# Reading the four score banks of an attention unit in one step instead of two

## The chip, the cores and the metric

The kernel runs on one core of a Trainium2 chip. The metric is the device time of one execution in microseconds. Before the change the median of three runs is 931.47 us (931.13 to 932.67).

## The reference, cut to what matters

Cross attention with a second, masked softmax over eight extra keys. For each of 4 batches there are 2048 query rows of width 640, 20 heads of 32 features, 120 text keys and 8 image-prompt keys.

```
q     = x @ w_q                                  # per head: 32 features
text  = softmax(q k^T / sqrt(32)) v              # 120 keys
mask  = 0 or -10000, from four boxes per batch   # 8 keys: 4 dummy, 4 boxes
ip    = softmax(q k_ip^T / sqrt(32) + mask) v_ip
out   = (text + ip) @ w_out + b_out + x
```

## The kernel before, in words

A setup phase (about the first 85 us, `keys_and_values`) makes keys, values and the mask. Then `attention` works on 16 tiles of 512 query rows (4 row tiles of 128). Each tile has 5 groups of 4 heads. One tile and one group make a unit; there are 80 units. Matrices are split in a high and a low part, so a product takes three matmuls.

A loop index i runs from 0 to 87, and every engine walks through it in its own queue, in an order written out by hand. In iteration i TensorE does: `project(i)`, 15 matmuls into q_bank; `output(i-8)`, 15 matmuls into o_bank; `value(i-3)`, 32 small matmuls of probabilities and values into pv_bank; `score(i)`, 48 small matmuls into s_bank. s_bank is four PSUM banks, one for each head, with 4 x 128 scores in each (120 text, 8 extra, for four row tiles). `score(i)` waits until all exponentials of unit i-1 have read s_bank (`exp_done`).

ScalarE, in iteration i: `exps(i-1, 0)` and `exps(i-1, 1)`, the exponentials of heads 0 and 1, four instructions each (L535); `q_high(i)` (L527); `exps` of heads 2 and 3; `ip_exps(i-1)` (L545); `split_x`, which makes x_hi for the next tile (L522): none in the first iteration of a tile, one in each of the next three, two in the fifth; `att_high(i-3)` (L551), which reads pv_bank.

VectorE, in iteration i: `read_scores(i-1, 0)` and `read_scores(i-1, 1)`, each a negated maximum over 120 scores (L581, tile top) and the add of the mask to the 8 extra ones (L583, tile ip_s) for two heads; `ip_max` (L589); `turn(i-2, 0)`, a transpose (L607); `q_low(i)` (L613); `turn(i-2, 1)`; `finish(i-8)` (L626); `reciprocals(i-1)` (L595, L599); `att_low(i-3)` (L618). The next iteration's reading of the scores stands behind `att_low` in this queue.

GpSimd scales the probabilities (L661, L666), shifts the extra scores (L653) and makes x_lo (L672). SyncE issues the DMAs, among them eight for each unit that bring the transposed blocks to by_key.

The semaphore `scores_read` counts the halves read: the exponentials of heads 0 and 1 wait for the first half, those of heads 2 and 3 for the second.

Of the kernel before, what the change touches and what calls it, by code (L numbers as in the profile page):

```python
# [9 lines left out]
ALU = mybir.AluOpType  # L10
ACT = mybir.ActivationFunctionType
AX_X = mybir.AxisListType.X

P = 128
B, S, D, C = 4, 2048, 640, 1024
HEADS, DH = 20, 32
KEYS, TEXT, IP = 128, 120, 8
BOXES = 4
W = 512
J = P // DH  # L20
G = HEADS // J
RT = W // P
# [12 lines left out]
def wait(engine, sem, value):  # L35

    if value > 0:
        engine.wait_ge(sem, value)
# [253 lines left out]
def attention(nc, ctx, sb, sem, xT, outT, wq_hi, wq_lo, wo_hi, wo_lo, bias, mask, keys_d, v_d):  # L292
# [18 lines left out]
    top = sb("top", [P, 2, J, RT])  # L311
    sums = sb("sums", [P, 2, RT * J])
    shares = sb("shares", [P, 2, 2, RT * J])
    ip_s = sb("ip_s", [P, J, RT, IP])
# [4 lines left out]
    def psum(name, shape):  # L319
        return ctx.enter_context(nc.psum_tensor(name, shape, F32))  # L320
# [3 lines left out]
    s_bank = psum("s_bank", [P, J, W])  # L324
# [10 lines left out]
    q_mm, x_used, score_mm, pv_mm, out_mm = sem("q_mm"), sem("x_used"), sem("score_mm"), sem("pv_mm"), sem("out_mm")  # L335
    q_hi_done, x_hi_done, att_hi_done = sem("q_hi_done"), sem("x_hi_done"), sem("att_hi_done")
    exp_done, ip_exp_done = sem("exp_done"), sem("ip_exp_done")
    q_lo_done, x_lo_done, att_lo_done = sem("q_lo_done"), sem("x_lo_done"), sem("att_lo_done")
    top_done, scores_read, ip_top_done, ip_sub_done = sem("top_done"), sem("scores_read"), sem("ip_top_done"), sem("ip_sub_done")
# [8 lines left out]
    def by_half(row):  # L348

        return row.rearrange("p (r a x) -> p a r x", r=RT, a=2)  # L350
# [4 lines left out]
    def is_unit(u):  # L355
        return 0 <= u < UNITS
# [8 lines left out]
    with nc.Block() as block:  # L365
# [145 lines left out]
        @block.scalar  # L511
        def _(act):
            def split_x(c):
                act.wait_ge(x_loaded[c % 2], 16 * (c // 2 + 1))
                if c >= XRING:

                    old = c - XRING
                    if old % G < G - 1:
                        act.wait_ge(x_used, (G - 1) * (old // G) + old % G + 1)
                    else:  # L520
                        act.wait_ge(q_mm, G * (old // G) + G)
                nc.scalar.activation(x_hi[:, c % XRING, :], x_raw[:, c % 2, :], ACT.Copy).then_inc(x_hi_done, 1)  # L522

            def q_high(u):
                act.wait_ge(q_mm, u + 1)
                wait(act, score_mm, u)
                nc.scalar.activation(q_hi[:, :], q_bank[:, :], ACT.Copy).then_inc(q_hi_done, 1)  # L527

            def exps(u, j):
                act.wait_ge(scores_read, 2 * u + j // 2 + 1)  # L530
                if j % 2 == 0:
                    wait(act, turned, 2 * (u - 2) + j // 2 + 1)
                for rt in range(RT):
                    at = rt * KEYS
                    last = nc.scalar.activation(probs[:, u % 2, j, rt, 0:TEXT], s_bank[:, j, at:at + TEXT], ACT.Exp,  # L535
                                                bias=top[:, u % 2, j, rt:rt + 1],
                                                accum_out=sums[:, 0, j * RT + rt:j * RT + rt + 1])
                last.then_inc(exp_done, 1)

            def ip_exps(u):  # L540
                act.wait_ge(ip_sub_done, u + 1)
                if u:

                    act.wait_ge(scaled, 3 * (u - 1) + 1)
                nc.scalar.activation(ip_e[:, :, :], ip_x[:, :, :], ACT.Exp).then_inc(ip_exp_done, 1)  # L545

            def att_high(u):
                t, g = divmod(u, G)
                act.wait_ge(pv_mm, u + 1)
                wait(act, out_mm, G * (t - 1))  # L550
                nc.scalar.activation(by_half(att_hi[:, t % 2, g, :]), by_row_tile(pv_bank), ACT.Copy).then_inc(att_hi_done, 1)  # L551

            for c in range(G):
                split_x(c)
            for i in range(LAST):
                s = i - SCORED
                if is_unit(s):
                    exps(s, 0)
                    exps(s, 1)
                if is_unit(i):  # L560
                    q_high(i)
                if is_unit(s):
                    exps(s, 2)
                    exps(s, 3)
                    ip_exps(s)
                for c in split_at(i):
                    split_x(c)
                if is_unit(i - VALUED):
                    att_high(i - VALUED)

        @block.vector
        def _(dve):
            def read_scores(u, half):
                heads = slice(2 * half, 2 * half + 2)
                bank = s_bank[:, heads, :].rearrange("p j (r n) -> p j r n", r=RT)
                if half == 0:
                    dve.wait_ge(score_mm, u + 1)

                    wait(dve, exp_done, J * (u - 1))
                    wait(dve, ip_sub_done, u)  # L580
                nc.vector.tensor_reduce(top[:, u % 2, heads, :], bank[:, :, :, 0:TEXT], AX_X, ALU.max, negate=True)  # L581
                row = (u // G) * RT
                nc.vector.tensor_tensor(ip_s[:, heads, :, :], bank[:, :, :, TEXT:],  # L583
                                        mask[:, row:row + RT, :].unsqueeze(1).to_broadcast([P, 2, RT, IP]),
                                        ALU.add).then_inc(scores_read, 1)

            def ip_max(u):
                dve.wait_ge(scores_read, 2 * u + 2)
                nc.vector.tensor_reduce(ip_top[:, :], ip_s[:, :, :, :].rearrange("p j r n -> p (j r) n"),  # L589
                                        AX_X, ALU.max).then_inc(ip_top_done, 1)  # L590

            def reciprocals(u):
                dve.wait_ge(ip_exp_done, u + 1)
                wait(dve, shares_done, u)
                nc.vector.tensor_reduce(sums[:, 1, :], ip_e[:, :, :], AX_X, ALU.add).then_inc(ip_sum_done, 1)  # L595
                dve.wait_ge(ip_sum_done, u + 1)
                dve.wait_ge(exp_done, J * u + J)
                wait(dve, scaled, 3 * (u - 1))
                nc.vector.reciprocal(shares[:, u % 2, :, :], sums[:, :, :]).then_inc(shares_done, 1)  # L599

            def turn(u, half):
                slot = u % 2
                dve.wait_ge(scaled, 3 * u + 2 + half)
                if half == 0:
                    wait(dve, by_key_loaded[slot], 16 * PERM * (u // 2))
                at = slice(2 * RT * half, 2 * RT * (half + 1))
                nc.vector.transpose(blocks[:, slot, :, :, at, :].rearrange("p l h i q -> p i (l h) q"),  # L607
                                    probs[:, slot, 2 * half:2 * half + 2, :, :].rearrange("p j r (n q) -> p (j r) n q", q=Q)
                                    ).then_inc(turned, 1)

            def q_low(u):
                dve.wait_ge(q_hi_done, u + 1)
                nc.vector.tensor_tensor(q_lo[:, :], q_bank[:, :], q_hi[:, :].bitcast(F32), ALU.subtract).then_inc(q_lo_done, 1)  # L613

            def att_low(u):
                t, g = divmod(u, G)
                dve.wait_ge(att_hi_done, u + 1)
                nc.vector.tensor_tensor(by_half(att_lo[:, t % 2, g, :]), by_row_tile(pv_bank),  # L618
                                        by_half(att_hi[:, t % 2, g, :].bitcast(F32)), ALU.subtract).then_inc(att_lo_done, 1)

            def finish(p):
                dve.wait_ge(out_mm, p + 1)
                dve.wait_ge(residual_loaded[p % 2], 16 * (p // 2 + 1))
                wait(dve, out_stored[p % 2], 16 * (p // 2))
                m = p % G
                nc.vector.scalar_tensor_tensor(out_sb[:, p % 2, :], o_bank[:, :], bias[:, m:m + 1],  # L626
                                               residual[:, p % 2, :], ALU.add, ALU.add).then_inc(out_done, 1)

            for i in range(LAST):
                s, r = i - SCORED, i - TURNED  # L630
                if is_unit(s):
                    read_scores(s, 0)
                    read_scores(s, 1)
                    ip_max(s)
                if is_unit(r):
                    turn(r, 0)
                if is_unit(i):
                    q_low(i)
                if is_unit(r):
                    turn(r, 1)  # L640
                if is_unit(i - OUT):
                    finish(i - OUT)
                if is_unit(s):
                    reciprocals(s)
                if is_unit(i - VALUED):
                    att_low(i - VALUED)
# [74 lines left out]
```

## Time and profile before

| | |
|---|---|
| median of 3 runs | 931.47 us |
| the profiled execution | 927.79 us |
| its span | 925.8 us |
| TensorE matmul busy | 873.5 us, 94% |
| VectorE busy | 642.9 us, 69% |
| ScalarE busy | 607.0 us, 66% |
| GpSimd busy | 442.3 us, 48% |

Times in a timeline are microseconds from the start of the span. PE is TensorE's matmuls, PEld its weight loads, DVE VectorE, ACT ScalarE, POOL GpSimd, SP SyncE. In a timeline, a duration can overlap the next start: an instruction that waits for nothing starts before the one ahead of it has left the pipeline. So steps are best measured from start to start. Idle time is shown with what ended it.

### The profile page before, as it was taken

How to read it: one execution, taken by the hardware profiler on the slowest of the kernel's cores; microseconds unless marked ns; L12 is line 12 of the kernel's file. 1: busy time of each engine (PE TensorE's matmuls, PEld its weight loads, DVE VectorE, ACT ScalarE, POOL GpSimd, SP SyncE). 2: the span in 40 equal slices, each digit the busy share in tenths (PEclk: the TensorE clock that was granted, in tenths of full speed). 3: DMA queues.
4: the chain of work that ended last, by engine and by line, in shares of the span. 5: the costliest groups of instructions: out<-in, count | busy, mean ns of one | idle time of the engine just before them, and what ended most of it. 6: DMA issues, size and time to landing. Idle time of an engine off the chain costs nothing.

```text
span 925.8 us, 24893 instructions
## 1 busy us (share of the span) xinstructions
PE 873.5 (94%) x9075; PEld 651.3 (70%) x9075; DVE 642.9 (69%) x1029; ACT 607.0 (66%) x2902; POOL 442.3 (48%) x404
## 2 busy tenths in 40 slices
PE   8995677899999999999999999999999999999976
PEld 3563555677777777777777777777777777777744
DVE  0701366687787877887888778787787787877831
ACT  0212377778778687777786877777778778687620
POOL 0001254565565564655646556556465555564510
PEclk9997688899999999999999999999999999999989
DMA  9736444577777778877777778777777777776662
GB/s 337 277 124 198 114 112 117 126 178 199 193 201 208 194 206 203 204 183 194 180 216 188 203 197 208 192 189 196 200 202 194 189 187 195 193 196 163 171 180 91
DMA packets 80533, 173.59 MB, mean 188 GB/s; under 512 B 15740, under 2 KB 21052, under 8 KB 80156
## 3 DMA queue, kind: packets, MB, share of 16 engines
q1 hardware_dynamic: 80412, 172.01, 69.9%
q8 instruction: 72, 1.18, 0.6%
q14 instruction: 49, 0.40, 0.1%
HBM read 63.16 MB, written 24.90 MB: 95 GB/s over the span
## 4 chain that ended last, share of the span: by engine, by line
PE 75%; issue 4%; POOL 4%; ACT 3%; DMA 2%; DVE 1%; SPq 1%; POOLq 0%; ACTq 0%
PE s_bank L467 12%; PE q_bank L448 11%; PE q_bank L449 9%; PE q_bank L450 9%; PE o_bank L495 9%; PE o_bank L497 9%; PE o_bank L496 9%; PE pv_bank L483 7%; ACT probs L535 3%; POOL probs L666 3%; DMA x_raw<-xT 1%; SPq L407 1%; DMA by_key<-blocks 1%; POOL x_lo L672 1%; DVE out_sb L626 0%
## 5 line engine op out<-in xcount | busy, mean ns | idle before, releaser
L535 ACT ACTIVATE probs<-s_bank,top 128x120 f32<-128x120 f32 x1280 | 445.5, 401 | 173.8 <-DVE ip_s L583 173.8
L535 ACT ACTIVATION_READ_ACCUMULATOR probs<-s_bank,top 128x1 f32 x1280 | 315.9, 247 | 0.0
L666 POOL TENSOR_TENSOR probs<-probs,shares 128x960 f32<-128x960 f32 x160 | 283.4, 1792 | 0.0
L672 POOL TENSOR_TENSOR x_lo<-x_raw,x_hi 128x512 fp32r<-128x512 f32 x80 | 101.8, 1282 | 358.6 <-ACT x_hi L522 358.6
L607 DVE STREAM_TRANSPOSE blocks<-probs 128x1024 f32<-128x1024 f32 x160 | 197.6, 1236 | 6.9 <-POOL probs L666 6.9
L581 DVE TENSOR_REDUCE top<-s_bank 128x8 f32<-128x960 f32 x160 | 184.3, 1152 | 12.4 <-PE s_bank L467 5.9
L448 PE MATMUL q_bank<-x_lo,wq_hi 128*128 128x512 f32 x400 | 172.9, 432 | 12.6 <-POOL x_lo L672 12.6
L495 PE MATMUL o_bank<-att_lo,wo_hi 128*128 128x512 f32 x400 | 159.6, 399 | 6.2 <-DVE out_sb L626 4.7
L449 PE MATMUL q_bank<-x_hi,wq_lo 128*128 128x512 f32 x400 | 162.5, 406 | 0.0
L450 PE MATMUL q_bank<-x_hi,wq_hi 128*128 128x512 f32 x400 | 162.4, 406 | 0.0
L497 PE MATMUL o_bank<-att_hi,wo_hi 128*128 128x512 f32 x400 | 158.6, 397 | 0.0
L496 PE MATMUL o_bank<-att_hi,wo_lo 128*128 128x512 f32 x400 | 158.6, 396 | 0.0
L467 PE MATMUL s_bank<-keys,q_hi 32*128 32x128 f32 x2560 | 128.0, 280 | 20.6 <-ACT probs L535 19.2
L467 PEld LDWEIGHTS s_bank<-keys,q_hi 32*128 32x128 f32 x2560 | 108.4, 190 | 54.0 <-issue 51.9
L613 DVE TENSOR_TENSOR q_lo<-q_bank,q_hi 128x512 fp32r<-128x512 f32 x80 | 55.4, 692 | 83.1 <-ACT q_hi L527 83.1
L626 DVE SCALAR_TENSOR_TENSOR out_sb<-o_bank,bias,residual 128x512 f32<-128x512 f32 x80 | 60.0, 750 | 69.0 <-PE o_bank L497 69.0
L448 PEld LDWEIGHTS q_bank<-x_lo,wq_hi 128*128 128x128 f32 x400 | 78.5, 196 | 36.0 <-ACT x_hi L522 11.6
L495 PEld LDWEIGHTS o_bank<-att_lo,wo_hi 128*128 128x128 f32 x400 | 75.5, 189 | 27.8 <-issue 7.6
L483 PE MATMUL pv_bank<-by_key,values 64*32 64x256 f32 x2560 | 88.4, 385 | 5.2 <-DMA by_key<-blocks 5.2
L467 PE MATMUL s_bank<-keys,q_lo 32*128 32x128 f32 x1280 | 91.7, 274 | 0.0
L450 PEld LDWEIGHTS q_bank<-x_hi,wq_hi 128*128 128x128 f32 x400 | 78.0, 195 | 19.5
L449 PEld LDWEIGHTS q_bank<-x_hi,wq_lo 128*128 128x128 f32 x400 | 78.8, 197 | 15.0
(54 smaller groups left out, 834.5 us busy)
## 6 DMA issues: line engine op xcount, KB each, us to landing
by_key<-blocks SPq DMA_DIRECT2D x640, 128.0 KB, 2.4
x_raw<-xT SPq DMA_DIRECT2D x80, 256.0 KB, 3.2
residual<-xT SPq DMA_DIRECT2D x80, 256.0 KB, 3.6
outT<-out_sb SPq DMA_DIRECT2D x80, 256.0 KB, 3.3
w_a<-wk SPq DMA_DIRECT2D x8, 320.0 KB, 6.1
w_c<-wv SPq DMA_DIRECT2D x1, 2560.0 KB, 13.6
w_b<-wkip SPq DMA_DIRECT2D x1, 2560.0 KB, 18.0
w_a<-wvip SPq DMA_DIRECT2D x1, 2560.0 KB, 9.1
```

The lines of the kernel that those rows point to most:

```text
L448: nc.tensor.matmul(q_bank[:, :], wq_hi[:, k, cols], x_lo[:, c % XRING, :], start=k == 0, stop=False)
L449: nc.tensor.matmul(q_bank[:, :], wq_lo[:, k, cols], x_hi[:, c % XRING, :], start=False, stop=False)
L450: last = nc.tensor.matmul(q_bank[:, :], wq_hi[:, k, cols], x_hi[:, c % XRING, :], start=False, stop=k == G - 1)
L467: last = nc.tensor.matmul(s_bank[:, j, cols], q[feats, cols], keys[feats, part, g, :], start=n == 0, stop=n == 2)
L483: last = nc.tensor.matmul(pv_bank[j * DH:(j + 1) * DH, half, 0:W // 2], values[rows, b % 2, h, head], by_key[rows, slot, :, h, j * RT:(j + ...
L495: nc.tensor.matmul(bank[:, :], wo_hi[:, k, cols], att_lo[:, t % 2, k, :], start=k == 0, stop=False)
L496: nc.tensor.matmul(bank[:, :], wo_lo[:, k, cols], att_hi[:, t % 2, k, :], start=False, stop=False)
L497: last = nc.tensor.matmul(bank[:, :], wo_hi[:, k, cols], att_hi[:, t % 2, k, :], start=False, stop=k == G - 1)
L535: last = nc.scalar.activation(probs[:, u % 2, j, rt, 0:TEXT], s_bank[:, j, at:at + TEXT], ACT.Exp, bias=top[:, u % 2, j, rt:rt + 1], accum ...
L581: nc.vector.tensor_reduce(top[:, u % 2, heads, :], bank[:, :, :, 0:TEXT], AX_X, ALU.max, negate=True)
L607: nc.vector.transpose(blocks[:, slot, :, :, at, :].rearrange("p l h i q -> p i (l h) q"), probs[:, slot, 2 * half:2 * half + 2, :, :].rear ...
L666: nc.gpsimd.tensor_tensor(part, part, shares[:, slot, 0, 8 * half:8 * half + 8].unsqueeze(2).to_broadcast([P, 8, TEXT]), ALU.mult).then_in ...
```

## The change

The scores of a unit are read by one maximum over all four banks and one add over all four heads. `scores_read` then counts units, and all four heads' exponentials wait for the whole unit.

```
             def exps(u, j):
-                act.wait_ge(scores_read, 2 * u + j // 2 + 1)
+                act.wait_ge(scores_read, u + 1)
                 if j % 2 == 0:
                     wait(act, turned, 2 * (u - 2) + j // 2 + 1)
...
-            def read_scores(u, half):
-                heads = slice(2 * half, 2 * half + 2)
-                bank = s_bank[:, heads, :].rearrange("p j (r n) -> p j r n", r=RT)
-                if half == 0:
-                    dve.wait_ge(score_mm, u + 1)
-
-                    wait(dve, exp_done, J * (u - 1))
-                    wait(dve, ip_sub_done, u)
-                nc.vector.tensor_reduce(top[:, u % 2, heads, :], bank[:, :, :, 0:TEXT], AX_X, ALU.max, negate=True)
+            def read_scores(u):
+                bank = s_bank[:, :, :].rearrange("p j (r n) -> p j r n", r=RT)
+                dve.wait_ge(score_mm, u + 1)
+
+                wait(dve, exp_done, J * (u - 1))
+                wait(dve, ip_sub_done, u)
+                nc.vector.tensor_reduce(top[:, u % 2, :, :], bank[:, :, :, 0:TEXT], AX_X, ALU.max, negate=True)
                 row = (u // G) * RT
-                nc.vector.tensor_tensor(ip_s[:, heads, :, :], bank[:, :, :, TEXT:],
-                                        mask[:, row:row + RT, :].unsqueeze(1).to_broadcast([P, 2, RT, IP]),
+                nc.vector.tensor_tensor(ip_s[:, :, :, :], bank[:, :, :, TEXT:],
+                                        mask[:, row:row + RT, :].unsqueeze(1).to_broadcast([P, J, RT, IP]),
                                         ALU.add).then_inc(scores_read, 1)
 
             def ip_max(u):
-                dve.wait_ge(scores_read, 2 * u + 2)
+                dve.wait_ge(scores_read, u + 1)
...
-                    read_scores(s, 0)
-                    read_scores(s, 1)
+                    read_scores(s)
```

## Rows read from the trace of the kernel before

**Rows 1.** Busy us by engine (instructions), PE clock, DMA share, GB/s, of one stretch.
```profile
core 0: us, PE busy (x) PEld busy (x) DVE busy (x) ACT busy (x) POOL busy (x), PEclk, DMA share, GB/s
...
196.00:876.00 680.00, 679.57 (x7704) 521.77 (x7700) 543.18 (x841) 514.36 (x2515) 382.72 (x348) 1.00 0.76 194
```

**Rows 2.** Waits from 200 to 880 us: us in total, times, longest.
```profile
ACT probs L535 <- DVE ip_s L583: 148.5, 70, 2.2
...
DVE att_lo L618 <- ACT att_hi L551: 31.4, 70, 0.9
```

**Rows 3.** Timeline, VectorE, one unit: start us, us, engine, line, operation, out<-in.
```profile
506.77 1.16 DVE L581 TENSOR_REDUCE top<-s_bank 128x8 f32<-128x960 f32 x1
507.85 0.21 DVE L583 TENSOR_TENSOR ip_s<-s_bank,mask 128x64 f32<-128x64 f32 x1
...
509.29 0.29 DVE L589 TENSOR_REDUCE ip_top<-ip_s 128x16 f32<-128x128 f32 x1
```

**Rows 4.** Timeline, ScalarE, the same unit.
```profile
508.10 0.36 ACT L535 ACTIVATE probs<-s_bank,top 128x120 f32<-128x120 f32 x1 [2.16 <-DVE ip_s L583]
...
513.97 0.42 ACT L545 ACTIVATE ip_e<-ip_x 128x128 f32<-128x128 f32 x1
514.17 0.74 ACT L522 ACTIVATE x_hi<-x_raw 128x512 fp32r<-128x512 f32 x1
515.04 0.60 ACT L551 ACTIVATE att_hi<-pv_bank 128x512 fp32r<-128x512 f32 x1
```

**Rows 5.** Timeline, both engines, the unit of a tile with two x_hi.
```profile
526.18 1.16 DVE L581 TENSOR_REDUCE top<-s_bank 128x8 f32<-128x960 f32 x1
...
533.58 1.25 ACT L522 ACTIVATE x_hi<-x_raw 128x512 fp32r<-128x512 f32 x2
534.62 0.70 ACT L551 ACTIVATE att_hi<-pv_bank 128x512 fp32r<-128x512 f32 x1
...
535.36 0.69 DVE L618 TENSOR_TENSOR att_lo<-pv_bank,att_hi 128x512 fp32r<-128x512 f32 x1 [0.66 <-ACT att_hi L551]
535.96 1.15 DVE L581 TENSOR_REDUCE top<-s_bank 128x8 f32<-128x960 f32 x1
```

**Rows 6.** Timeline, VectorE: first maxima of units 9, 46 and 79.
```profile
196.22 1.15 DVE L581 TENSOR_REDUCE top<-s_bank 128x8 f32<-128x960 f32 x1
...
555.30 1.16 DVE L581 TENSOR_REDUCE top<-s_bank 128x8 f32<-128x960 f32 x1
...
876.12 1.16 DVE L581 TENSOR_REDUCE top<-s_bank 128x8 f32<-128x960 f32 x1
```

**Rows 7.** Timeline, three engines, one of the first units.
```profile
154.89 1.16 DVE L581 TENSOR_REDUCE top<-s_bank 128x8 f32<-128x960 f32 x1 [0.60 <-PE s_bank L467]
...
162.99 0.36 ACT L545 ACTIVATE ip_e<-ip_x 128x128 f32<-128x128 f32 x1
...
163.30 0.34 PE L467 MATMUL s_bank<-keys,q_hi 32*128 32x128 f32 x4 [2.50 <-ACT probs L535]
```

**Rows 8.** Timeline, TensorE: first and last score matmuls of one unit.
```profile
505.16 0.33 PE L467 MATMUL s_bank<-keys,q_hi 32*128 32x128 f32 x4
...
506.44 0.28 PE L467 MATMUL s_bank<-keys,q_hi 32*128 32x128 f32 x4
```

**Rows 9.** Instruction groups, 200 to 800 us: busy us, mean ns of one, idle before.
```profile
L589 DVE TENSOR_REDUCE ip_top<-ip_s 128x16 f32<-128x128 f32 x61 | 17.5, 286 | 2.1
```

**Rows 10.** The maximum's line alone: ns min/median/max, first and last start.
```profile
L581 DVE TENSOR_REDUCE top<-s_bank x160: 1147/1148/1159, 103.2 to 877.3; 128x8 f32<-128x960 f32 x160
```

**Rows 11.** Chain of waits near 155 us: start us, us, what.
```profile
154.85 0.72 PE q_bank L448
...
157.67 0.23 PE q_bank L448
```

**Rows 12.** Timeline, TensorE, in the last iterations.
```profile
881.99 0.48 PE L495 MATMUL o_bank<-att_lo,wo_hi 128*128 128x512 f32 x1 [0.95 <-DVE out_sb L626]
882.30 0.39 PE L496 MATMUL o_bank<-att_hi,wo_lo 128*128 128x512 f32 x1
882.53 0.39 PE L497 MATMUL o_bank<-att_hi,wo_hi 128*128 128x512 f32 x1
```

## The prediction

> **What bounds the kernel now.** I read the busy time by stretch first. From 196 to 876 us, which is 70 of the 80 units, TensorE is busy 679.6 of 680 us at full clock, and VectorE, ScalarE and GpSimd have 20% to 44% left [rows 1]. By that view alone, a change on VectorE is free. The list of waits in the same stretch says otherwise: ScalarE stands idle 70 times, 148.5 us in all, for VectorE's reading of the scores, so 2.1 us in each unit [rows 2]. The question is whether ScalarE can start its exponentials later without anything late behind it. For that I followed the timelines around one unit, calling D the moment when VectorE starts the first maximum of a unit.
>
> After D, the first half is read in 1.33 us: the maximum at 506.77, the mask add at 507.85, the first exponential at 508.10 [rows 3, 4]. ScalarE then runs without a pause: 16 exponentials and one q_hi, 5.87 us, until ip_e at 513.97; x_hi follows 0.20 later; att_hi stands at 515.04, only because the value product had not ended [rows 4]. Behind att_hi, VectorE makes att_lo, and only behind att_lo in its queue is the next D.
>
> So there is a ring: D, exponentials, ip_e, x_hi, att_hi, att_lo, D. Its bare length is seen where it already binds, in the one unit of a tile with two x_hi: D at 526.18, next D at 535.96, which is 9.78 [rows 5]. Its parts: 1.33 + 5.87 + 0.20, then two x_hi in 1.04 (533.58 to 534.62), then att_hi to att_lo 0.74, then att_lo to D 0.60 [rows 5]; they sum to 9.78. So one x_hi costs 0.52, and the ring is 9.26 with one x_hi and 8.74 with none. TensorE's own work between two D is 9.70: five units take 48.53, from 506.77 to 555.30 [rows 3, 6]. A ring with one x_hi has only 0.44 us to spare.
>
> A second ring goes through TensorE: the scores of a unit overwrite s_bank, so they wait for the last exponential of the unit before. Where this wait binds, scores start 0.31 after ip_e starts (162.99 to 163.30) [rows 7]; they take 1.56 (505.16 to 506.44 plus 0.28) and D is 0.05 behind them [rows 3, 8]. Length now: 1.33 + 5.87 + 0.31 + 1.56 + 0.05 = 9.12, to spare 0.58.
>
> **The change part by part.** Two maxima of 960 elements become one of 1920. The trace has no such shape. Reductions of 128 and 960 elements take 286 and 1148 ns, so 1.04 ns per element [rows 9, 10], and 1920 come to 1148 + 960 x 1.04 = 2.15 us. The add goes from 64 to 128 elements: 0.21 us [rows 3] plus 64 at the same slope is 0.28. The add now starts 2.08 after D instead of 1.08, and ScalarE starts 0.32 behind that: at 2.40 instead of 1.33. The delay is 1.07 us in each unit. Bounds for it: if nothing of the fixed parts were saved, ScalarE would start where today's second half ends. That is no later than ip_top at 509.29, 2.52 after D, a delay of 1.19 [rows 3]. If the whole fixed part vanished, 1920 elements and 128 at 1.04 ns are 2.13 us, with 0.04 to the start 2.17, a delay of 0.84. I take 1.07, the value of the slope.
>
> What is saved: ip_top comes 2.40 after D instead of 2.52, so VectorE's queue is 0.12 us shorter in each unit. VectorE is no bound: it waits for att_hi in every unit [rows 2], so I cost this gain at nothing. The waits that change their count, in ScalarE's exponentials and VectorE's ip_max, cost nothing of their own; exponentials 0 and 1 lose their head start over the second half, which is the 1.07 already counted. Heads 2 and 3 were never late.
>
> The Trainium skill ("VectorE: DVE Perf Modes", section "Rules for kernel authors") advises to minimise the number of operations, since each flushes the pipeline. The trace agrees with the size of this, 0.12 us a unit; it does not touch the sum, and the time it would give alone is the second rival below.
>
> Now the rings with 1.07 more. Ring through att_lo: 10.33 with one x_hi, 10.85 with two, 9.81 with none. Ring through the scores: 10.19 always. TensorE: 9.70. Each interval is the longest of the three. A tile has three units with one x_hi, one with two, one with none: 3 x 10.33 + 10.85 + 10.19 = 52.03 instead of 48.53, so 3.50 more. What could be late beside these is not: q_hi waits for eight exponentials, to 5.10 after D, and TensorE's 15 matmuls of 0.23 [rows 11] have q_bank ready before 4; reciprocals start 8.7 after D, end before 9.4, and att_lo comes at 9.7; the transposes and DMAs move about a microsecond later in a period that is 0.6 longer.
>
> - Of the 70 intervals between 196.22 and 876.12 [rows 6], 65 are 13 tiles: 13 x 3.50 = 45.5 us. The last five are the last tile's and have no x_hi: 5 x (10.19 - 9.70) = 2.5. Together 48.0.
> - The first nine intervals, from 103.2 [rows 10] to 196.22 [rows 6], have no output products yet; there the ring through the scores binds now, with a late q_bank in it: ip_e 8.10 after D (154.89 to 162.99) [rows 7]. After it is 2.40 + 5.87 = 8.27, so 0.17 more in seven of them, 1.2; the eighth is TensorE's, no change; the ninth has two x_hi, 10.85 instead of 9.77, 1.1. Together 2.3.
> - Behind the last D a chain of exponentials, scaling, transposes, DMAs and products leads to the end: 1.1, nothing hides it.
>
> The sum is 51.4 us. Against the profiled execution, 927.79 us (span 925.8), it gives 979.2. The median of the runs shown, 931.47, is 3.7 above that execution, so I forecast 982.9, rounded to 983: slower by 5.5%.
>
> **The rivals.** Hidden (no change): ScalarE's 2.1 us of idle time takes up the 1.07. For it: the wait is twice the delay, and TensorE is full. Against it: that idle time ends at D and thus lies inside the ring, as 9.78 of the unit with two x_hi shows. Time 931.5.
>
> Faster: VectorE's queue sets the pace, and each unit gains the 0.12 us of two saved fixed parts. It decides if D is held by VectorE's earlier work and not by att_hi; then 80 x 0.12 = 9.6 us less, 921.9. Against it: VectorE waits for att_hi in all 70 units, 31.4 us [rows 2].
>
> Clock: TensorE now idles 0.5 to 1.2 us before the scores of each unit, and its granted clock falls. In the first units it idles 2.5 us [rows 7], and six matmuls behind the scores then take 2.82 us (154.85 to 157.67), against 0.23 each at full clock [rows 11]: 1.42 more. With that in each unit TensorE would need 11.12: 70 x 1.41 + 3.4 = 102 us more, 1034. Against it: a pause of 0.95 us at 881 left the matmuls 0.23 apart [rows 12]. The Trainium skill ("TensorE: Matmul & The Clock Gate", section "A second HAM failure mode: psum-queue depth-cycling") tells of a kernel whose TensorE paused briefly between groups of matmuls in each iteration, and whose clock went back and forth; that is this rival, and the row at 881 speaks against it.
>
> Scores only: att_hi and att_lo are not in the way, every interval is 10.19: 70 x 0.48 + 2.3 + 1.1 = 37, so 968.5. The row of 9.78 speaks against it; I keep it as the lower edge.
>
> **How the numbers follow.** Forecast 0.82 and scores only 0.04, both slower; clock 0.05; hidden 0.06; faster 0.03. Range: the bounds of the delay move 80 units by -0.23 and +0.12, so 983 - 18 = 965 and 983 + 10 = 993. I go to 963, which takes in the scores-only case, and to 998, for some units with a lower clock. About 0.2% is what a measurement can tell from no change here. Slower by more than that 0.91, within it 0.06, faster 0.03.
>
> **What the profile of the changed kernel would show.** A maximum of 128x1920 near 2.15 us and an add near 0.28. D to first exponential 2.40. ScalarE's wait for the score reading near 3.2 us a unit instead of 2.1. D to D 10.33 three times, 10.85, 10.19. TensorE idle for the first time in the steady stretch, about 0.7 us a unit, put down to the exponentials, its clock still 1.00. VectorE starts the maximum without a wait for the scores in units with an x_hi. The forecast is wrong if D to D stays 9.70, which says the ring has slack that I did not see, or if the clock leaves 1.00 between 200 and 870 us.

## The result, and the profile after

The changed kernel takes 982.72 us (median of 4, 982.45 to 983.91) against 931.3 us, the median of the kernel before with one more run than in the table above; the ratio is 1.0551, with an interval from 1.0531 to 1.0572. It is slower by 5.5%. Its profiled execution took 982.53 us, span 980.5.

The page of the changed kernel, its busy times and its chain that ended last by engine (shares of the span):

```profile
PE 886.0 (90%) x9075; PEld 658.9 (67%) x9075; DVE 624.8 (64%) x869; ACT 599.7 (61%) x2902; POOL 441.4 (45%) x404
...
ACT 45%; DVE 17%; PE 13%; issue 10%; POOL 3%; DMA 2%; SPq 1%; ACTq 0%; POOLq 0%
```

VectorE is busy 18 us less and has 160 instructions fewer, and the kernel is 51 us slower. The chain is now ScalarE and VectorE; TensorE holds 13% of it, where it held 75% before. The stretch of 200 to 930 us shows the same (columns as in [rows 1]):

```profile
200.00:930.00 730.00, 689.32 (x7668) 527.17 (x7672) 526.20 (x700) 507.70 (x2515) 381.30 (x347) 0.99 0.71 180
```

TensorE is idle for 40.7 of 730 us; before it was idle for 0.4 of 680 [rows 1]. Its mean granted clock is 0.99, where it was 1.00. The waits from 200 us on (us in total, times, longest):

```profile
ACT probs L535 <- DVE ip_s L581: 220.0, 70, 3.5
...
PE s_bank L467 <- ACT probs L535: 39.5, 65, 1.1
...
DVE att_lo L616 <- ACT att_hi L551: 25.3, 53, 0.9
DVE top L579 <- PE s_bank L467: 5.2, 17, 0.3
```

ScalarE's wait for the reading of the scores was 2.1 us a unit [rows 2] and is 3.1. TensorE now waits for the exponentials in 65 units, a wait that the kernel before did not have in its steady units. The maximum is held by the scores in only 17 cases, close to the 18 units without an x_hi; in the others it follows att_lo. Both loops of the prediction are seen here: the ring through att_lo and the ring through the scores.

The timeline of one unit without an x_hi, VectorE and ScalarE:

```profile
565.41 0.69 DVE L616 TENSOR_TENSOR att_lo<-pv_bank,att_hi 128x512 fp32r<-128x512 f32 x1 [0.85 <-ACT att_hi L551]
566.02 2.15 DVE L579 TENSOR_REDUCE top<-s_bank 128x16 f32<-128x1920 f32 x1
568.09 0.28 DVE L581 TENSOR_TENSOR ip_s<-s_bank,mask 128x128 f32<-128x128 f32 x1
...
568.40 0.36 ACT L535 ACTIVATE probs<-s_bank,top 128x120 f32<-128x120 f32 x1 [3.02 <-DVE ip_s L581]
...
574.27 0.41 ACT L545 ACTIVATE ip_e<-ip_x 128x128 f32<-128x128 f32 x1
574.47 0.69 ACT L551 ACTIVATE att_hi<-pv_bank 128x512 fp32r<-128x512 f32 x1
...
576.23 2.16 DVE L579 TENSOR_REDUCE top<-s_bank 128x16 f32<-128x1920 f32 x1 [0.30 <-PE s_bank L467]
```

D, the start of the first maximum of a unit, is at 566.02, straight behind att_lo, because two x_hi went before. The exponentials start 2.38 later, ip_e 5.87 behind that, and the next D, 576.23, waits for the scores: 10.21. The unit before started at 555.20, so it took 10.82; the three others of a tile take 10.30.

### The profile page after: what moved, and what is told of

It is laid out like the page before. It is cut to its first block, busy times and chain, and to the rows that moved or that the text cites. A ratio compares the mean times of both kernels' runs of the same rounds, so it can differ in the third digit from the quotient of the medians.

```text
span 980.5 us, 24733 instructions
## 1 busy us (share of the span) xinstructions
PE 886.0 (90%) x9075; PEld 658.9 (67%) x9075; DVE 624.8 (64%) x869; ACT 599.7 (61%) x2902; POOL 441.4 (45%) x404
## 3 DMA queue, kind: packets, MB, share of 16 engines
q8 instruction: 72, 1.18, 0.6%
## 4 chain that ended last, share of the span: by engine, by line
ACT 45%; DVE 17%; PE 13%; issue 10%; POOL 3%; DMA 2%; SPq 1%; ACTq 0%; POOLq 0%
ACT probs L535 34%; DVE top L579 14%; PE s_bank L467 4%; ACT x_hi L522 4%; ACT q_hi L527 3%; ACT att_hi L551 3%; POOL probs L663 2%; PE q_bank L448 2%; ACT ip_e L545 1%; PE o_bank L495 1%; DVE ip_s L581 1%; PE q_bank L449 1%; PE q_bank L450 1%; PE o_bank L497 1%; PE o_bank L496 1%
## 5 line engine op out<-in xcount | busy, mean ns | idle before, releaser
L448 PE MATMUL q_bank<-x_lo,wq_hi 128*128 128x512 f32 x400 | 175.9, 440 | 12.4 <-POOL x_lo L669 12.4
L467 PEld LDWEIGHTS s_bank<-keys,q_hi 32*128 32x128 f32 x2560 | 117.5, 190 | 96.8 <-issue 94.7
L579 DVE TENSOR_REDUCE top<-s_bank 128x16 f32<-128x1920 f32 x80 | 172.1, 2151 | 12.8 <-PE s_bank L467 12.1
L449 PE MATMUL q_bank<-x_hi,wq_lo 128*128 128x512 f32 x400 | 165.9, 415 | 0.0
L450 PE MATMUL q_bank<-x_hi,wq_hi 128*128 128x512 f32 x400 | 165.4, 414 | 0.0
L467 PE MATMUL s_bank<-keys,q_lo 32*128 32x128 f32 x1280 | 99.6, 274 | 0.0
L497 PEld LDWEIGHTS o_bank<-att_hi,wo_hi 128*128 128x128 f32 x400 | 75.4, 188 | 18.5
```

Source lines behind the costliest of these rows:

```text
L448: nc.tensor.matmul(q_bank[:, :], wq_hi[:, k, cols], x_lo[:, c % XRING, :], start=k == 0, stop=False)
L449: nc.tensor.matmul(q_bank[:, :], wq_lo[:, k, cols], x_hi[:, c % XRING, :], start=False, stop=False)
L450: last = nc.tensor.matmul(q_bank[:, :], wq_hi[:, k, cols], x_hi[:, c % XRING, :], start=False, stop=k == G - 1)
L467: last = nc.tensor.matmul(s_bank[:, j, cols], q[feats, cols], keys[feats, part, g, :], start=n == 0, stop=n == 2)
L497: last = nc.tensor.matmul(bank[:, :], wo_hi[:, k, cols], att_hi[:, t % 2, k, :], start=False, stop=k == G - 1)
L579: nc.vector.tensor_reduce(top[:, u % 2, :, :], bank[:, :, :, 0:TEXT], AX_X, ALU.max, negate=True)
```

## The experiments

The ratio of a run is taken against runs of the kernel before of the same session: median 930.13 us (7 runs) for the first four kernels below (the changed kernel with the filled pause is the fourth), and 928.71 (29 runs) for the others.

**The delay without the merge.** Two maxima and two adds as before, but every exponential waits for both.

```
-                act.wait_ge(scores_read, 2 * u + j // 2 + 1)
+                act.wait_ge(scores_read, 2 * u + 2)
```

> The kernel before, with its two maxima and two adds, but all four heads' exponentials wait for the second half: the delay without the merge. If the delay is what costs, ScalarE starts 2.52 us after D (1.19 more than before), and the intervals from D to D become 10.43 (one x_hi), 10.95 (two), 10.33 (none): about 8 us slower than the changed kernel, near 991 us. If something in the merged instructions themselves costs (four banks in one instruction), this kernel stays near 931 or well under the changed one.

Measured: 994.63 us (992.87 to 998.09), ratio 1.0697 (1.0659 to 1.0735). D at 507.37 and the first exponential:

```profile
507.37 1.15 DVE L581 TENSOR_REDUCE top<-s_bank 128x8 f32<-128x960 f32 x1
...
509.88 0.36 ACT L535 ACTIVATE probs<-s_bank,top 128x120 f32<-128x120 f32 x1 [3.15 <-DVE ip_s L583]
```

ScalarE starts 2.51 after D, and the intervals are 10.43, 10.95 and 10.34, as the theory has them. The late signal alone makes the loss, since nothing else was changed. The time is 3.6 us over the 991 expected. Six of the steady intervals, 11.25 us each, take 0.8 more than the theory has; in the one looked at, the granted clock was 0.50 from 370 to 372 us. The merge itself is worth 12 us by the medians and 10 by the profiled executions, because with it the exponentials start 2.38 after D and not 2.51.

**Half of the delay.** As many instructions as before, three heads in the first reading and one in the second.

```
-                act.wait_ge(scores_read, 2 * u + j // 2 + 1)
+                act.wait_ge(scores_read, 2 * u + j // 3 + 1)
...
-                heads = slice(2 * half, 2 * half + 2)
+                heads = slice(0, 3) if half == 0 else slice(3, 4)
...
```

> The kernel before, with as many instructions, but the first maximum and add read three heads and the second one: the exponentials start 0.54 us later instead of 1.07. Theory of the ring with 0.44 us to spare: intervals 9.76, 10.28 (two x_hi) and 9.62, so 9 us over the 70 steady units, some 0.5 to 2 in the first ones and 0.5 at the end: 941 to 943. If the cost were in proportion to the delay from zero on, it would be half of the change's 51 us, 957. If the merge alone costs, no change, 931.

Measured: 941.4 us (938.76 to 943.75), ratio 1.0119 (1.0081 to 1.0157). The D of four units in a row:

```profile
483.58 1.65 DVE L581 TENSOR_REDUCE top<-s_bank 128x12 f32<-128x1440 f32 x1
...
493.87 1.65 DVE L581 TENSOR_REDUCE top<-s_bank 128x12 f32<-128x1440 f32 x1
...
503.55 1.66 DVE L581 TENSOR_REDUCE top<-s_bank 128x12 f32<-128x1440 f32 x1 [0.31 <-PE s_bank L467]
...
513.32 1.65 DVE L581 TENSOR_REDUCE top<-s_bank 128x12 f32<-128x1440 f32 x1
```

The first interval is the unit with two x_hi, 10.29, the second the one without, 9.68, the third the first with one, 9.77. ScalarE starts 1.85 after D, 0.52 later than before. Half of the delay costs a fifth of the loss. So the time does not follow the delay from zero on; there is slack first, of 0.44 us in the ring with one x_hi and none in the one with two.

**The ring through att_lo cut.** The changed kernel, with att_lo behind the next reading of the scores.

```
                     read_scores(s)
+                if is_unit(i - VALUED - 1):
+                    att_low(i - VALUED - 1)
+                if is_unit(s):
                     ip_max(s)
...
                     reciprocals(s)
-                if is_unit(i - VALUED):
-                    att_low(i - VALUED)
```

> The changed kernel, but att_lo of a unit is made behind the next reading of the scores in VectorE's queue instead of ahead of it. Theory of two rings: the one through att_hi and att_lo is cut, the one through the scores stays, so every interval is 10.21 and not 10.30, 10.81 and 10.21; 14 us less, and up to 4 us more because TensorE's pause no longer reaches 1.1 us and its clock does not fall between 200 and 900 us: 965 to 969. If only the ring through the scores matters, no change, 983. If att_lo's place was the whole cost, 931.

Measured: 968.28 us (966.58 to 969.82), ratio 1.0408 (1.0377 to 1.0439), 14 us less than the changed kernel. Two D in the timeline, and behind them the maximum's row in the list of waits from 200 to 900 us:

```profile
504.89 2.16 DVE L579 TENSOR_REDUCE top<-s_bank 128x16 f32<-128x1920 f32 x1 [0.85 <-PE s_bank L467]
...
515.11 2.16 DVE L579 TENSOR_REDUCE top<-s_bank 128x16 f32<-128x1920 f32 x1 [0.85 <-PE s_bank L467]
```

```profile
DVE top L579 <- PE s_bank L467: 59.0, 68, 1.6
```

The steady interval is 10.22 in every unit but two, and the maximum waits for the scores 68 times, where it did so 17 times. So the ring through att_lo was the longer one in most units, and the ring through the scores holds what is left. The two others took 10.99 and 10.71: there the value matmuls, which stand ahead of the scores in TensorE's queue, waited 1.22 and 0.94 us for the blocks of by_key (at 379.65 and 584.49 us).

**TensorE's pause filled.** The changed kernel, with 16 value matmuls of each unit done once more. The same insertion went into the kernel before.

```
                 wait(pe, att_lo_done, u)
+                for h in (0,):
+                    for j in range(J):
+                        for half in range(2):
+                            rows = slice(half * 2 * Q, (half + 1) * 2 * Q)
+                            head = slice((J * g + j) * DH, (J * g + j + 1) * DH)
+                            nc.tensor.matmul(pv_bank[j * DH:(j + 1) * DH, half, 0:W // 2], values[rows, b % 2, h, head],
+                                             by_key[rows, slot, :, h, j * RT:(j + 1) * RT, :].rearrange("p a r q -> p r a q"),
+                                             start=h == 0, stop=True)
                 for h in range(2):
```

In the changed kernel:

> The changed kernel, with 16 of the 32 value matmuls of each unit done once more before the real ones, 0.51 us of extra work for TensorE in each unit and 41 us over all. Theory that TensorE has left the critical path: no slower than the changed kernel, and 2 to 4 us faster if the filled pause keeps the granted clock at 1.00 where it fell four times between 200 and 900 us: 979 to 984. If TensorE were still the bound, 41 us slower, 1024.

In the kernel before:

> The kernel before, with the same 16 extra value matmuls in each unit that cost the changed kernel nothing. Theory that TensorE sets the pace there: each of the 70 steady intervals grows from 9.70 by 0.51 to 10.21, 36 us, and the last units by 0.5 each: 965 to 969. If the ring of ScalarE and VectorE were the bound in the kernel before too, little change, 931.

Measured: 983.3 us (978.32 to 984.1), ratio 1.0552 (1.0508 to 1.0597), which is the changed kernel's own; and 961.15 us (958.78 to 963.93), ratio 1.0342 (1.0308 to 1.0376). The same work costs nothing in one kernel and 32 us in the other. By stretch, first the changed kernel with it, then the kernel before with it:

```profile
200.00:930.00 730.00, 716.96 (x8880) 548.73 (x8871) 527.75 (x704) 510.23 (x2521) 383.52 (x349) 1.00 0.71 181
```

```profile
200.00:900.00 700.00, 700.00 (x8697) 537.82 (x8696) 535.26 (x831) 508.08 (x2483) 378.06 (x343) 1.00 0.73 186
```

TensorE is full in the second and still idle for 13 us in the first. In the kernel before each interval grew from 9.70 to 10.14, so 16 matmuls cost 0.43 us and not the 0.51 expected; that is why it came out 4 us under the expected 965 to 969.

In the changed kernel the filled pause did keep the clock at 1.00 through the steady units: from D 9 to D 79 it took 727.2 us, where the changed kernel took 730.6. But it lost this elsewhere: 3 us behind the last D, where there are extra matmuls too and the clock fell in another place (0.66 from 950 to 960 us, where the changed kernel had 1.00), 0.7 in the first nine intervals, and 1.2 ahead of the first D, where no extra matmul stands. How the 3 us divide between the matmuls and the clock was not measured.

**A shorter ring in the kernel before.** Heads 0 and 1 read one by one, 2 and 3 together.

```
-                act.wait_ge(scores_read, 2 * u + j // 2 + 1)
+                act.wait_ge(scores_read, 3 * u + min(j, 2) + 1)
...
-                heads = slice(2 * half, 2 * half + 2)
+                heads = (slice(0, 1), slice(1, 2), slice(2, 4))[half]
...
+                    read_scores(s, 2)
```

> The kernel before, with the scores read in three steps, head 0, head 1, then heads 2 and 3: ScalarE starts 0.8 us after D instead of 1.33, VectorE has two more instructions in each unit. Theory of the threshold: the rings get 0.53 shorter, TensorE stays at 9.70, nothing is gained in the steady units; the first ones wait for q_bank all the same: no change, 929 to 932. If each unit's time followed the start of the exponentials, 0.53 less in 80 units, 42 us faster, 888.

Measured: 929.54 us (12 runs) against 928.71, ratio 1.0006 (0.9989 to 1.0022): no change. With the changed kernel and the first two experiments it gives four points on the start of the exponentials, each by its trace: 0.54 us earlier 0%, 0.52 later 1.2%, 1.05 later 5.5%, 1.18 later 7.0%.

**The first units kept warm.** The kernel before, units 0 to 4 with their value matmuls three times. The insertion is the one above with `for h in ((0, 1) * 2 if u < 5 else ())` and `stop=h == 1`.

> The kernel before, but units 0 to 4, in whose iterations TensorE pauses 2.5 us because there are no output products yet, do their value matmuls three times, 2.0 us of extra work each. Theory that the pause makes the granted clock fall, and that this lengthens the first intervals: they shrink from 10.4 to about 9.3 in five units, and the one after from 10.8 to 9.7, 6 us in all: 924 to 926. If the lower clock in the first units costs nothing, or does not come from the pause, no change or up to 2 us slower.

Measured: 925.43 us (12 runs) against 928.71, ratio 0.9958 (0.9941 to 0.9976): faster than both kernels, by 0.4%. From 150 to 190 us, first this kernel, then the kernel before:

```profile
150.00:190.00 40.00, 36.12 (x598) 27.62 (x599) 30.69 (x48) 31.10 (x157) 22.33 (x21) 1.00 0.59 139
```

```profile
150.00:190.00 40.00, 32.82 (x396) 25.13 (x381) 28.49 (x45) 28.09 (x140) 20.89 (x20) 0.87 0.56 130
```

With more work TensorE was granted 1.00 instead of 0.87. The interval from unit 5 to 6 went from 10.37 to 9.25, but of the five that were to come down to about 9.3 only two did. The gain is 3.3 us, short of the 6 expected. One part of that is the first interval, which nothing was done to: it took 12 us in this execution, with a clock of 0.66 from 110 to 120 us, and 10.3 with 0.83 in the kernel before.

**Warm first units and short rings.** The same, with the scores read in three steps and att_lo behind the second.

```
                     read_scores(s, 1)
+                if is_unit(i - VALUED - 1):
+                    att_low(i - VALUED - 1)
+                if is_unit(s):
+                    read_scores(s, 2)
                     ip_max(s)
...
-                if is_unit(i - VALUED):
-                    att_low(i - VALUED)
```

> The kernel before with three edits: the extra value matmuls in units 0 to 4, the scores read in three steps (heads 0, 1, and 2 with 3), and att_lo made behind the second of these in VectorE's queue. In the steady units TensorE is the bound, so no gain there. In the first units both rings are shorter by 0.5 and the one through att_lo is cut: another 0.5 us in five of them against the kernel with the extra matmuls alone: 921 to 925. If the first units are held by q_bank and not by the rings, as that kernel alone.

Measured: 926.71 us (12 runs), ratio 0.9964 (0.9948 to 0.9981): no better than the extra matmuls alone, and above the 921 to 925 expected. In the profiled execution the intervals from unit 2 on are 9.97, 9.55, 8.78 and 8.85, but the next is 11.80: TensorE is idle for 2.1 us there, until the blocks of by_key arrive. The rest was not followed up.

## Why the prediction was right, and where it was not

The median came out at 982.72 against 983. The working is best judged on the profiled executions, where 51.4 us were forecast and 980.5 - 925.8 = 54.7 measured:

| stretch | before | after | change | forecast |
|---|---|---|---|---|
| D 0 to D 9 | 93.0 | 97.5 | +4.5 | +2.3 |
| D 9 to D 79 | 679.9 | 730.6 | +50.7 | +48.0 |
| D 79 to the end | 49.7 | 49.4 | -0.3 | +1.1 |

So the nearness of 983 owes something to chance, in two ways. The profiled execution before was 3.7 us under the median that the forecast took, and the one after was not under its own. And inside the steady stretch an unforeseen 3.8 us of low clock stands against rings that came out about 1.2 us shorter than worked out. By its own last sign, a clock that leaves 1.00 between 200 and 870 us, the forecast was wrong on that step.

**The cost of the merged instructions** held. The maximum takes 2.15 us and the add 0.28, as extrapolated from [rows 9, 10], and ScalarE starts 2.38 after D (forecast 2.40).

**The two rings** held, and the runs showed each. Intervals of 10.30, 10.82 and 10.21 were forecast as 10.33, 10.85 and 10.19. Cutting the one through att_lo left 10.22 in all steady units but two. The step that decided the sign was to see that ScalarE's idle 2.1 us [rows 2] is a part of the ring, and that 9.78 in the unit with two x_hi [rows 5] is its bare length. The hidden rival falls with that: slack was 0.44 us, not 2.1.

**TensorE's new slack** held, a little smaller: it waits 0.56 us a unit for the exponentials (39.5 us in 70 units), where about 0.7 was forecast, and the 16 extra matmuls in each unit cost nothing.

**The clock step missed.** I forecast 1.00 in the steady units, from one pause of 0.95 us that had left it alone [rows 12]; the term for the clock was put at nothing on that one row. TensorE now has pauses of 0.4 to 0.5 us in four units of a tile and one of 1.04 in the fifth. The row where it resumed, at 313 us, and two later ones:

```profile
313.05 0.33 PE L467 MATMUL s_bank<-keys,q_hi 32*128 32x128 f32 x4 [1.03 <-ACT probs L535]
...
314.94 0.63 PE L449 MATMUL q_bank<-x_hi,wq_lo 128*128 128x512 f32 x1
315.37 0.63 PE L450 MATMUL q_bank<-x_hi,wq_hi 128*128 128x512 f32 x1
```

and the same place by stretch:

```profile
313.00:314.00 1.00, 0.95 (x34) 0.98 (x36) 0.83 (x3) 0.59 (x2) 0.11 (x1) 1.00 0.77 168
...
315.00:316.00 1.00, 1.00 (x4) 0.81 (x3) 1.00 (x1) 0.00 (x0) 1.00 (x1) 0.50 0.61 131
```

The clock fell to 0.50, which is 1.2 GHz, behind the pauses at 313, 470, 627 and 784 us; matmuls then stood 0.43 apart instead of 0.23, and the interval was 11.26 instead of 10.30. Four times 0.96 make 3.8 us; the steady stretch is only 2.7 over the forecast because the rings were slightly shorter than worked out. In other tiles the same pause changed nothing. At 209 us, for example, the matmuls behind it stood 0.24 apart:

```profile
209.20 0.33 PE L467 MATMUL s_bank<-keys,q_hi 32*128 32x128 f32 x4 [1.04 <-ACT probs L535]
...
212.66 0.40 PE L450 MATMUL q_bank<-x_hi,wq_hi 128*128 128x512 f32 x1
212.90 0.39 PE L448 MATMUL q_bank<-x_lo,wq_hi 128*128 128x512 f32 x1
```

Why the clock fell behind four of these pauses and not behind the others is open. Where the pause before the scores was shorter, at most 0.5 us with att_lo later and 0.64 with the filled pause, the clock was 1.00 all through the steady units; the two waits for by_key with att_lo later, 1.22 and 0.94 us, did not lower it either. So the clock rival held in part, at a 25th of its price. The Trainium skill, "TensorE: Matmul & The Clock Gate", section "A second HAM failure mode: psum-queue depth-cycling", tells of a clock that goes back and forth where TensorE idles briefly between groups of matmuls. These four falls are of that kind; I gave too much weight to one row against it.

**The first nine intervals** cost 2.2 more than forecast, mostly from the same step. I had left the clock where it was. In one unit the pause ahead of the scores got longer, 2.94 us (scores at 153.60) against 2.19 (at 152.99 before), and behind it the slow stretch grew. The chain of waits of the changed kernel near 156 us (start us, us, what) shows its first matmul and the last of twelve:

```profile
155.76 0.72 PE q_bank L448
...
160.75 0.43 PE q_bank L450
```

There are twelve matmuls at the low clock where the kernel before had six [rows 11], and three intervals took 11.1 to 11.5. The scores at 175.75 ran at the low clock too (0.50 from 175 to 180 us), though the pause before them, 2.41 us, was no longer than the 2.50 before. TensorE had also waited 1.54 us for by_key ahead of 172.24 there; whether that lowered the clock is open. A smaller part of the 2.2 is not the clock: the forecast let seven of these units reach ip_e 8.10 after D, as one row had it, but in the fifth of them q_bank was less late and the kernel before reached it after 7.78 (144.91 to 152.69). So the merge cost 0.5 there by the ring alone, not 0.17, and that interval grew by 0.8 in all.

**Behind the last D** the delay arrived as forecast: the last value product starts 21.1 after D instead of 20.1. But more of the outputs behind it ran at full clock this time, a clock step again, and this time a gain by luck: from the last att_lo at 954.06 to the first result is 4.5 us, against 5.8 before. That gave back 1.3 us.

**The faster rival** falls: VectorE is 18 us less busy, and the kernel is slower. The 10 to 12 us that the first experiment puts on the merge came through the earlier start of the exponentials, inside the ring, not through VectorE's queue.

## What to carry to other kernels

Where two engines hand work back and forth, an idle wait of 2 us may hold little slack or none (0.44 us with one x_hi here, none with two): follow the loop from one start to the next start of the same instruction, and compare its bare length with the period. A unit in which the loop already binds, however slightly (9.78 against 9.70 here), gives that length for free. Splitting a reading so that its consumer starts early is worth its extra fixed cost as long as the loop through the consumer sets the pace; here the split in two was worth 51 us, and a third part brought nothing. Merging a reading should be worth its saved fixed cost where no such loop is near to binding; no run here shows such a case.

## What was not expected of the hardware

The granted clock fell behind a pause of 1.04 us on TensorE in 4 tiles and stayed at 1.00 in others, in the same kernel and at the same place of the tile. Extra matmuls beside a pause can make a kernel faster: with them the clock from 150 to 190 us was 1.00 instead of 0.87, and the total 0.4% less. Executions of nearly the same first units differ by the place where the clock rises: the first interval took 10.3 us with a mean clock of 0.83 from 110 to 120 us, and 12.05 us with 0.66 in the kernel that reads the scores in three steps.
